# Softplus of the step sizes: one scan with Horner's rule in place of a series of small instructions

## The chip, the cores and the metric

The kernel runs on one core of a Trainium2 chip. The metric is the device time of one execution in microseconds (us); lower is better. Before the change the median of three runs was 1157.11 us (1156.80 to 1157.16).

A core has engines that run their own instruction streams in order and meet at semaphores: PE (TensorE, matmuls; its weight loads are listed as PEld), DVE (VectorE), ACT (ScalarE), POOL (GpSimd) and the queues that issue transfers (SP among them).

## What is computed

Eight images of 1024 tokens with 128 channels go through an attention over the image, a state-space layer (Mamba 2 with 8 heads) and a mixture of eight experts. The change concerns one line of the state-space layer, the step sizes `dt`, 8 numbers for each token:

```python
zxbcdt = jnp.einsum('bld,ed->ble', xn, W_in)
dt = zxbcdt[..., -NHEADS:]
...
dt = jax.nn.softplus(dt + dt_bias)
dA = jnp.exp(dt * -jnp.exp(A_log))
...
state = state * dA_t[:, :, None, None] + (dt_t[:, :, None] * x_t)[..., None] * B_t[:, None, None, :]
y = jnp.einsum('bhpn,bn->bhp', state, C_t)
```

Both versions write softplus(u) as max(u, 0) + log(1 + x) with x = exp(-|u|), which lies between 0 and 1.

## The kernel before, in words

The tokens are cut into 64 tiles of 128 (one for each partition), eight tiles to an image. The first part of the program is a software pipeline over these tiles, one step for each tile (`step(base, i)`, base the first tile of an image, i from 0 to 7). A step holds work of several tiles at once: the attention scores of tile i, the attention output of tile i-1, the projections of a pair of tiles a few places back, the state-space layer of tiles i-6 and i-7, and the routing to the experts of an earlier image. The second part (`slot_groups`) runs the experts over gathered rows. Nothing sorts the work: within each engine the order is that of the code of `step`, written out by hand, and semaphores (`upto`) hold an engine until another has got far enough.

The softplus stands in the even steps (`front_b`), for two tiles at a time, so that its operand is 128 partitions by 2 x 8 = 16 elements. There are 32 such steps, from step i = 4 of the first image to step i = 2 behind the last. What stands around it on each engine, with the lines of the profile:

- DVE takes u from the projection (L1477), makes -|u| (L1491) and, here, max(u, 0) (L1492). It then scales the convolved input by the step sizes of an earlier pair (`XDT`, L1498, behind ACT's copy `GT`, L830).
- ACT makes x = exp(-|u|) (L847, 16 elements).
- DVE computes 2 log-like terms from x: 2 + x (L1503), its reciprocal (L1512), z = x / (2 + x) (L1519), z squared (L1526), and five steps of a polynomial in z squared (L1533 to L1557). The last instruction adds max(u, 0) and writes `DT` (L1559). Each of them waits for the one before it (`Steps.settle`). Other work of the step stands between them where there is any: the reciprocal of the softmax sums (L1509) in every step, and in steps i = 0 and i = 2 the routing of an earlier image (L1239 to L1307).
- Behind `DT` on DVE come, in this order: `M` (L1584, decay times scores, which waits for ACT's `ED`, L854), the attention output `TA` (L1601, behind PE's L574), the residual (L1609, L1614), statistics (L1619 to L1634), in steps i = 4 and i = 6 `QL` (L1209, the low part of the next image's queries, behind ACT's `QH`, L739), then `YO`, `ST` (L1643, L1653).
- At the start of the next, odd, step DVE makes `CT` (L1455) out of PE's cumulative sums (L654, which need `DT`).

PE waits for these in the next steps: L496 (scores) for `QL`, L519 for `CT`, L509 for `ST`; L558 (transpose of the gated output) waits for `YG`, which POOL makes (L1103) from DVE's `Y2`. POOL also multiplies `XW` (L1109) right behind `XDT`, normalises (L1143 to L1150), and writes the rows for the experts (L1165).

## Time and profile before

| | us |
|---|---|
| median of the three runs | 1157.11 |
| span of the profiled execution, first to last instruction | 1156.2 |
| PE busy | 1052.0 (91%) |
| DVE busy | 840.3 (73%) |
| ACT busy | 760.0 (66%) |
| POOL busy | 625.2 (54%) |

The page gives the profiled execution by its span alone; the median of the runs is 0.9 us above it, for what lies before the first and behind the last instruction. A busy share is a mean over the whole span. A row of the timeline has the start and the length of an instruction in us, its engine, its line, its operands (out<-in, partitions by elements) and, in square brackets, how long the engine sat idle before it and what ended that. The granted clock of PE (PEclk) is 1.00 at the full 2.4 GHz and 0.50 at 1.2 GHz.

### The profile page before, as it was taken

To read this page: it belongs to the slowest core of one execution; us is meant where nothing else is said; L and a number is where in the kernel's file an instruction comes from. 1 tells how busy PE (TensorE), PEld (TensorE's weight loads), DVE (VectorE), ACT (ScalarE), POOL (GpSimd) and SP (SyncE) were. 2 spreads that over 40 slices of the span, in tenths; PEclk is the share of its full clock that TensorE was granted. 3 is DMA by queue.
4 is the path that set the end of the run, shared out by engine and by line. 5 is a ranking of instruction groups with operands and counts; after the bars stand their busy time and mean duration, and the time that the engine had idled before them with its cause. 6 is when DMAs were issued, how large, how long until landed. Compare 5 with 4: busy or idle time off the path is not lost.

```text
span 1156.2 us, 28221 instructions
## 1 busy us (share of the span) xinstructions
PE 1052.0 (91%) x7924; PEld 957.2 (83%) x7924; DVE 840.3 (73%) x3054; ACT 760.0 (66%) x1914; POOL 625.2 (54%) x987
## 2 busy tenths in 40 slices
PE   4889999999999999999999999888889999999993
PEld 3678888888887888888888787777788999999893
DVE  3588888988988888898898888877535554444564
ACT  2677677777767867777776776666556666666551
POOL 8123443467557466656655745654755466444442
PEclk9999999999999999999999999989989999999997
DMA  7300000001000100100100000010112222223566
GB/s 216 72 3 29 12 3 30 7 25 41 10 30 10 41 20 12 48 7 26 40 15 25 9 23 11 16 45 28 42 52 64 65 80 80 78 73 101 169 183 186
DMA packets 66405, 58.66 MB, mean 51 GB/s; under 512 B 12869, under 2 KB 56429, under 8 KB 66253
## 3 DMA queue, kind: packets, MB, share of 16 engines
q1 hardware_dynamic: 48237, 34.54, 10.8%
q0 software_dynamic: 8704, 17.97, 4.7%
q10 hardware_dynamic: 9312, 4.33, 1.4%
q8 instruction: 69, 1.13, 0.4%
q14 instruction: 83, 0.68, 0.2%
HBM read 32.67 MB, written 25.21 MB: 50 GB/s over the span
## 4 chain that ended last, share of the span: by engine, by line
PE 47%; issue 17%; DVE 14%; POOL 12%; ACT 4%; DMA 3%; SPq 2%; DVEq 1%; POOLq 0%; ACTq 0%
PE pY L690 6%; PE pX L685 6%; PE pc L519 5%; PE pa L574 3%; PE pb L702 3%; PE pd L702 3%; DVE CV L1449 2%; PE pY L483 2%; DMA GX<-rows_by_expert 2%; POOL rows_by_expert L1165 2%; POOL YG L1103 2%; POOL st L1146 2%; PE pc L523 1%; POOL STE L1094 1%; PE pX L496 1%
## 5 line engine op out<-in xcount | busy, mean ns | idle before, releaser
L1054 POOL DMA_INDIRECT results_by_choice<-YE,DIX x144 | 144.5, 1003 | 147.3 <-ACT YE L948 120.4
L1165 POOL DMA_INDIRECT rows_by_expert<-XA,SL x128 | 148.1, 1157 | 36.8 <-issue 36.2
L1711 DVE TENSOR_TENSOR V<-XT,pY 128x384 f32<-128x384 f32 x132 | 73.1, 554 | 125.6 <-ACT XT L938 117.8
L519 PEld LDWEIGHTS pc<-XDT,M 128*128 128x128 f32 x1024 | 124.1, 193 | 12.9 <-issue 8.9
L1449 DVE SCALAR_TENSOR_TENSOR CV<-XBC,cw,CV 128x256 f32<-128x256 f32 x288 | 129.9, 505 | 0.0
L574 PE MATMUL pa<-V,PT 128*128 128x128 f32 x1024 | 128.9, 280 | 0.7 <-DVE XDT L1498 0.6
L519 PE MATMUL pc<-XDT,M 128*128 128x64 f32 x1024 | 122.9, 273 | 5.3 <-DVE CT L1455 5.3
L574 PEld LDWEIGHTS pa<-V,PT 128*128 128x128 f32 x1024 | 120.7, 193 | 3.4 <-issue 1.3
L1103 POOL TENSOR_TENSOR YG<-Y,SZ 128x256 f32<-128x256 f32 x64 | 46.4, 725 | 142.5 <-DVE Y L1485 128.8
L1460 DVE TENSOR_REDUCE NM<-pX 128x1 f32<-128x1024 f32 x64 | 78.1, 1220 | 48.7 <-PE pX L498 48.6
L930 ACT ACTIVATE XT<-pa 128x128 f32<-128x128 f32 x132 | 36.5, 277 | 106.4 <-PE pa L676 106.3
L821 ACT ACTIVATE PR<-pX,NM 128x1024 f32<-128x1024 f32 x64 | 71.3, 1114 | 42.8 <-DVE NM L1460 42.7
L792 ACT ACTIVATE PT<-pY 128x1024 f32<-128x1024 f32 x64 | 65.5, 1023 | 42.3 <-PE pY L483 42.3
L1584 DVE TENSOR_TENSOR M<-ED,GT 128x1024 f32<-128x1024 f32 x64 | 78.5, 1226 | 13.4 <-ACT ED L854 13.0
L483 PE MATMUL pY<-ident,PR 128*128 128x128 f32 x512 | 68.4, 277 | 1.5 <-ACT PR L821 1.5
L483 PEld LDWEIGHTS pY<-ident,PR 128*128 128x128 f32 x512 | 60.6, 147 | 5.2 <-ACT PR L821 1.9
L938 ACT ACTIVATE XT<-pX 128x384 f32<-128x384 f32 x132 | 64.0, 485 | 1.1 <-PE pX L685 1.1
L854 ACT ACTIVATE ED<-pY 128x1024 f32<-128x1024 f32 x64 | 64.5, 1008 | 0.0
L1094 POOL TENSOR_TENSOR STE<-ST,ETOT 32x256 f32<-32x256 f32 x56 | 39.1, 698 | 43.7 <-DVE ST L1653 43.6
L496 PE MATMUL pX<-QH 128*128 128x512 f32 x128 | 56.2, 439 | 5.9 <-DVE QL L1209 5.9
L685 PE MATMUL pX<-XT,PR 128*128 128x128 f32 (+1 forms) x396 | 55.6, 277 | 2.8 <-ACT XT L930 2.4
L685 PE MATMUL pX<-XT,X 128*128 128x128 f32 (+1 forms) x396 | 55.4, 276 | 1.4 <-ACT XT L930 1.4
(322 smaller groups left out, 3043.3 us busy)
## 6 DMA issues: line engine op xcount, KB each, us to landing
GX<-rows_by_expert SPq DMA_DIRECT2D x144, 65.0 KB
XT<-in_xT_dram SPq DMA_DIRECT2D x8, 512.0 KB, 4.0
X<-in_x_dram SPq DMA_DIRECT2D x16, 256.0 KB, 3.0
out_dram<-T ACTq DMA_DIRECT2D x16, 256.0 KB
results_by_choice<-YE,DIX POOLq DMA_INDIRECT x144
rows_by_expert<-XA,SL POOLq DMA_INDIRECT x128, 2.6
XBC<-results_by_choice SPq DMA_DIRECT2D x8, 256.0 KB, 3.9
XA<-results_by_choice SPq DMA_DIRECT2D x8, 256.0 KB, 5.0
```

The lines of the kernel that those rows point to most:

```text
L483: last = nc.tensor.transpose(pY[:, P * j:P * j + P], PR[:, P * j:P * j + P], ident[:])
L519: mm(pc[:, 64 * h:64 * h + 64], M[:, h, :], XDT[:, e % 2, HD * h:HD * h + 64], start=h == 0, stop=False, skip_group_check=True)
L574: last = mm(pa[:, 0:C], PT[:, P * j:P * j + P], V[:, j, :], start=j == 0, stop=j == NT - 1)
L685: last = mm(pX[0:hn, 512 * par + P * k:512 * par + P * k + P], WS[par][:, 0, h0:h0 + hn], GXT[par], start=True, stop=True, skip_group_chec ...
L821: A(PR[:], pX[:], ACT.Exp, bias=NM[:, i:i + 1], accum_out=RS[:, i:i + 1]).then_inc(s("exp_ready"), 1)
L1054: g.indirect_dma_start(yg, bass.IndirectOffsetOnAxis(ap=DIX[:, slot, :], axis=0), YE[:, slot, :], None).then_inc(s(f"ye{slot}_scattered"), 16)
L1103: g.tensor_tensor(YG[:], Y2[:], SZ[:, (base + e) // 2 % 3, e % 2, :], ALU.mult).then_inc(s("yg_ready"), 1)
L1165: g.indirect_dma_start(xg, bass.IndirectOffsetOnAxis(ap=SL[:, j // NT, j % NT:j % NT + 1], axis=0), XA[:, j // NT, j % NT, :], None).then_ ...
L1449: return stt(CV[:, m, :], XBC[:, m, fo + tap:fo + tap + 256], cw[:, m, tap:tap + 1], CV[:, m, :], ALU.mult, ALU.add)
L1460: v.tensor_reduce(NM[:, i:i + 1], pX[:], AX.X, ALU.max, negate=True).then_inc(s("nm_ready"), 1)
L1584: tt(M[:], ED[:], GT[:, None, :].broadcast_to([P, H, P]), ALU.mult).then_inc(s("m_ready"), 1)
L1711: tt(HT[par].rearrange("p k t -> p (k t)"), SH[:, par, :], pY[:, 512 * par:512 * par + HP3], ALU.mult).then_inc(s("hh_ready"), 1)
```

## The change

Softplus is taken with log(1 + x) = x times a polynomial of degree eight in x, by Horner's rule. ACT writes x nine times for each of the 16 elements (L847 of before; its output is now 128 x 16 x 9) into `XREP`, whose first column of ten holds zero. One scan on DVE runs along 16 x 10 = 160 elements with state = state * XREP + cpow: where XREP is zero, the state begins anew with the highest coefficient, and after nine more elements it is the value for one of the 16. A last instruction adds max(u, 0), takes every tenth element of the scan's output and writes `DT`. POOL fills the constants once at the start, with eleven memsets.

```diff
-    ATANH = [1.0, 0.33333157962211934, 0.20012429465084794, 0.1398064909942622, 0.14087686162896493]
+    LOG1P = [0.9999999403953552, -0.4999949336051941, 0.3331909775733948, -0.2484298199415207, 0.19106005132198334,
+             -0.13663242757320404, 0.07822591066360474, -0.029505213722586632, 0.0052326880395412445]
+    POW = len(LOG1P)
+    LEN = POW + 1
...
-        dts = sb("dts", [P, 10, 2, H])
+        dts = sb("dts", [P, 2, 2, H])
+        XREP, HORNER, cpow = (sb(n, [P, 2 * H, LEN]) for n in ("XREP", "HORNER", "cpow"))
+        flat = lambda a: a[:].rearrange("p a k -> p (a k)")
...
-                    A(dts[:, 2], dts[:, 1], ACT.Exp).then_inc(s("enau_ready"), 2)
+                    A(XREP[:, :, 1:], dts[:, 1].rearrange("p a (h k) -> p (a h) k", k=1).broadcast_to([P, 2 * H, POW]), ACT.Exp).then_inc(s("enau_ready"), 2)
...
             g.iota(iota8[:], [[1, E]], base=0, channel_multiplier=0, **lazy)
+            g.memset(XREP[:, :, 0:1], 0.0)
+            for k, c in enumerate(LOG1P[::-1] + [0.0]):
+                g.memset(cpow[:, :, k:k + 1], c)
...
-                    ts(dts[:, 3], dts[:, 0], 0.0, None, ALU.max)
-                    steps = Steps(dve, "softplus_steps", base, fb, 2, 8)
...
-                if front_b:
-                    upto(dve, "enau_ready", base, fb + 2)
-                    ts(dts[:, 4], dts[:, 2], 2.0, None, ALU.add).then_inc(s("e2_ready"), 2)
...
-                if front_b:
-                    upto(dve, "e2_ready", base, fb + 2)
-                    steps.did(v.reciprocal(dts[:, 9], dts[:, 4]))
...
                 if front_b:
-                    steps.settle()
-                    steps.did(tt(dts[:, 5], dts[:, 2], dts[:, 9], ALU.mult))
+                    upto(dve, "enau_ready", base, fb + 2)
+                    v.tensor_tensor_scan(flat(HORNER), flat(XREP), flat(cpow), 0.0, ALU.mult, ALU.add).then_inc(s("log1p_ready"), 2)
                 if i == 0 and routes:
                     inverse_sums(b)
                 if i == 2 and routes:
                     one_hots(b)
-                if front_b:
-                    steps.settle()
-                    steps.did(tt(dts[:, 6], dts[:, 5], dts[:, 5], ALU.mult))
                 if i == 0 and routes:
                     shares(b)
                 if i == 2 and routes:
                     both_hot(b)
                 if front_b:
-                    steps.settle()
-                    steps.did(ts(dts[:, 7], dts[:, 6], ATANH[4], None, ALU.mult))
+                    upto(dve, "log1p_ready", base, fb + 2)
+                    stt(DT[:, fpar], dts[:, 0], 0.0, HORNER[:, :, POW].rearrange("p (a h) -> p a h", a=2), ALU.max, ALU.add).then_inc(s("dt_ready"), 2)
...
-                    steps.did(stt(dts[:, 7], dts[:, 8], ATANH[0], dts[:, 5], ALU.add, ALU.mult), True)
-                    steps.settle()
-                    stt(DT[:, fpar], dts[:, 7], 2.0, dts[:, 3], ALU.mult, ALU.add).then_inc(s("dt_ready"), 2)
```

The order of PE, ACT and SP is as it was. On DVE the work moves at two kinds of places. The first is an even step without routing (i = 4 or 6). Here DVE's order before, from behind `XDT` to `M`; `dts` holds the terms of the series, `RG` the reciprocal softmax sums:

```order
L1503 TENSOR_SCALAR dts<-dts 128x16
L1509 RECIPROCAL RG<-RS 128x1
L1512 RECIPROCAL dts<-dts 128x16
L1519 TENSOR_TENSOR dts<-dts 128x16
L1526 TENSOR_TENSOR dts<-dts 128x16
L1533 TENSOR_SCALAR dts<-dts 128x16
L1540 SCALAR_TENSOR_TENSOR dts<-dts 128x16
L1547 SCALAR_TENSOR_TENSOR dts<-dts 128x16
L1552 SCALAR_TENSOR_TENSOR dts<-dts 128x16
L1557 SCALAR_TENSOR_TENSOR dts<-dts 128x16
L1559 SCALAR_TENSOR_TENSOR DT<-dts 128x16
L1584 TENSOR_TENSOR M<-ED,GT 128x1024
```

The same place of the changed kernel, from `XDT` on (its own line numbers; the scan is listed under the name of the instruction family that it belongs to):

```order
L1504 TENSOR_TENSOR XDT<-pa,DT 128x256
L1512 RECIPROCAL RG<-RS 128x1
L1519 SCALAR_TENSOR_TENSOR HORNER<-XREP,cpow 128x160
L1530 SCALAR_TENSOR_TENSOR DT<-dts,HORNER 128x16
L1567 TENSOR_TENSOR M<-ED,GT 128x1024
L1584 SCALAR_TENSOR_TENSOR TA<-pa,RG,X 128x128
```

Between `XDT` and `M` stood eleven instructions and stand three. The instruction for max(u, 0), ahead of `XDT`, is gone too.

The second place is a step i = 0 with routing, on DVE (`r` and `PB` are the softmax sums and shares of the routing, `M<-PB` its eight largest shares). Before:

```order
L1512 RECIPROCAL dts<-dts 128x16
L1239 TENSOR_REDUCE r<-PB 128x8
L1519 TENSOR_TENSOR dts<-dts 128x16
L1244 RECIPROCAL r<-r 128x8
L1526 TENSOR_TENSOR dts<-dts 128x16
L1249 TENSOR_TENSOR PB<-PB,r 128x64
L1533 TENSOR_SCALAR dts<-dts 128x16
L1256 MAX M<-PB 128x8 x4
L1540 SCALAR_TENSOR_TENSOR dts<-dts 128x16
```

And in the changed kernel:

```order
L1512 RECIPROCAL RG<-RS 128x1
L1247 TENSOR_REDUCE r<-PB 128x8
L1519 SCALAR_TENSOR_TENSOR HORNER<-XREP,cpow 128x160
L1252 RECIPROCAL r<-r 128x8
L1257 TENSOR_TENSOR PB<-PB,r 128x64
L1530 SCALAR_TENSOR_TENSOR DT<-dts,HORNER 128x16
L1264 MAX M<-PB 128x8 x8
L1567 TENSOR_TENSOR M<-ED,GT 128x1024
```

The routing's own instructions keep their order; the steps of the series that stood between them are gone, and the scan stands where z = x / (2 + x) stood.

## Rows read from the trace of the kernel before

**Rows 1.** The page, engines: busy us (share of the span) xinstructions.

```profile
PE 1052.0 (91%) x7924; PEld 957.2 (83%) x7924; DVE 840.3 (73%) x3054; ACT 760.0 (66%) x1914; POOL 625.2 (54%) x987
```

**Rows 2.** Waits of PE over the span: who <- for whom: us in total, times, longest.

```profile
PE pb L558 <- POOL YG L1103: 24.6, 58, 2.5
...
PE pd L509 <- DVE ST L1653: 7.0, 12, 1.3
PE pX L496 <- DVE QL L1209: 5.9, 10, 2.0
PE pc L519 <- DVE CT L1455: 5.3, 4, 2.4
...
PE pc L654 <- DVE DT L1559: 1.7, 1, 1.7
...
PE pX L433 <- DVE XT L1340: 1.5, 2, 1.4
```

**Rows 3.** Timeline of a step i = 6 without routing, from `XDT` to the next step.

```profile
540.10 0.42 DVE L1498 TENSOR_TENSOR XDT<-pa,DT 128x256 f32<-128x256 f32 x1 [0.46 <-ACT GT L830]
...
540.61 0.62 POOL L1109 TENSOR_TENSOR XW<-XDT,DEC 128x256 f32<-128x256 f32 x1 [0.32 <-DVE XDT L1498]
...
540.73 1.00 ACT L854 ACTIVATE ED<-pY 128x1024 f32<-128x1024 f32 x1
...
542.89 1.23 DVE L1584 TENSOR_TENSOR M<-ED,GT 128x1024 f32<-128x1024 f32 x1
...
544.07 0.69 ACT L739 ACTIVATE QH<-pX,pcol 128x512 fp32r<-128x512 f32 x1 [1.30 <-PE pX L419]
...
545.22 0.75 DVE L1209 SCALAR_TENSOR_TENSOR QL<-pX,pcol,QH 128x512 fp32r<-128x512 f32 x1
...
546.12 0.47 PE L496 MATMUL pX<-QH 128*128 128x512 f32 x1 [0.44 <-DVE QL L1209]
```

**Rows 4.** Groups by line and form: xcount | busy us, mean ns | idle before.

```profile
L1449 DVE SCALAR_TENSOR_TENSOR CV<-XBC,cw,CV 128x256 f32<-128x256 f32 x288 | 129.9, 505 | 0.0
...
L1567 DVE TENSOR_TENSOR R<-CT,C 128x16 f32<-128x16 f32 x32 | 12.9, 404 | 0.8
L1209 DVE SCALAR_TENSOR_TENSOR QL<-pX,pcol,QH 128x512 fp32r<-128x512 f32 x16 | 11.9, 750 | 4.3 <-ACT QH L739 4.3
...
L1519 DVE TENSOR_TENSOR dts<-dts 128x16 f32<-128x16 f32 x32 | 8.8, 274 | 0.6
...
L1526 DVE TENSOR_TENSOR dts<-dts 128x16 f32<-128x16 f32 x32 | 5.5, 173 | 0.6
...
L847 ACT ACTIVATE dts<-dts 128x16 f32<-128x16 f32 x32 | 6.9, 215 | 1.4 <-DVE dts L1491 0.7
```

**Rows 5.** Timeline, PE at the first cumulative sums.

```profile
50.40 0.40 PE L654 MATMUL pc<-DT,tri 128*128 128x16 f32 x2 [1.67 <-DVE DT L1559]
```

**Rows 6.** Timeline, POOL's first work in the pipeline, behind all of its constants.

```profile
36.15 0.19 POOL L1143 TENSOR_SCALAR st<-MV 128x2 f32<-128x2 f32 x1 [9.13 <-DVE MV L1634]
```

**Rows 7.** Timeline, the long waits of PE behind 715 us.

```profile
717.11 1.97 PE L519 MATMUL pc<-XDT,M 128*128 128x64 f32 x16 [1.35 <-DVE CT L1455]
...
740.41 1.97 PE L519 MATMUL pc<-XDT,M 128*128 128x64 f32 x16 [1.23 <-DVE CT L1455]
...
746.38 0.44 PE L558 MATMUL pb<-ident,YG 128*128 128x128 f32 x2 [2.51 <-POOL YG L1103]
...
766.52 2.92 PE L519 MATMUL pc<-XDT,M 128*128 128x64 f32 x16 [2.42 <-DVE CT L1455]
...
790.97 0.30 PE L433 MATMUL pX<-ident,GX 128*128 128x128 f32 x1 [1.35 <-DVE XT L1340]
```

**Rows 8.** Stretches: length, busy us (xinstructions) by engine, PEclk, DMA share, GB/s.

```profile
764.00:766.50 2.50, 0.09 (x1) 0.01 (x1) 2.50 (x12) 2.50 (x8) 2.15 (x2) 1.00 0.19 57
767.30:774.10 6.80, 6.80 (x34) 6.49 (x34) 2.70 (x19) 2.60 (x10) 4.48 (x12) 0.50 0.18 40
...
61.70:66.50 4.80, 2.12 (x14) 1.32 (x13) 4.09 (x14) 3.73 (x10) 0.04 (x1) 1.00 0.00 0
```

More of the change, by code:

```diff
@@ L1537, in step @@
                     both_best(b)
-                if front_b:
-                    steps.settle()
-                    steps.did(stt(dts[:, 8], dts[:, 7], ATANH[3], dts[:, 6], ALU.add, ALU.mult))
                 if i == 0 and routes:
@@ L1544, in step @@
                     not_zero(b)
-                if front_b:
-                    steps.settle()
-                    steps.did(stt(dts[:, 7], dts[:, 8], ATANH[2], dts[:, 6], ALU.add, ALU.mult))
                 if i == 2 and routes:
                     inverse(b)
-                if front_b:
-                    steps.settle()
-                    steps.did(stt(dts[:, 8], dts[:, 7], ATANH[1], dts[:, 6], ALU.add, ALU.mult))
                 if i == 2 and routes:
                     gates(b)
-                if front_b:
-                    steps.settle()
-                    steps.did(stt(dts[:, 7], dts[:, 8], ATANH[0], dts[:, 5], ALU.add, ALU.mult), True)
-                    steps.settle()
-                    stt(DT[:, fpar], dts[:, 7], 2.0, dts[:, 3], ALU.mult, ALU.add).then_inc(s("dt_ready"), 2)
                 if decays:
```

## The prediction

> **What bounds the kernel now.** I first read the engines [rows 1]: PE is busy for 91% of the span, DVE for 73%, so that microseconds saved on DVE are worth nothing in themselves. DVE loses busy time in 32 steps; only what PE waits for at the end of such a step can shorten the program. So the second view is the list of PE's waits [rows 2]. The reader is to sort it by what stands behind the softplus in DVE's order. The largest wait, 24.6 us for `YG`, is a ring of its own: PE's products, DVE's `Y2`, POOL's product, PE again. `Y2` stands ahead of the softplus in DVE's order, so the softplus can't move it. The 7.0 us for `ST` come at the end of odd steps, which hold no softplus; between the two DVE waits for PE's scores, and that wait swallows what it was early. What remains is `QL` (5.9 us, ten times), `CT` (5.3 us, four times), `DT` itself (1.7 us, once) and `XT` (1.5 us, nearly all of it one wait). These 14.4 us are all that the change can touch by way of waits. The third view is the timeline of one step [rows 3], which tells how far DVE can move before another engine holds it.
>
> **Step without routing.** `XDT` ends at 540.52 and `M` starts at 542.89, 2.37 us later [rows 3]; eleven small instructions stand between, ten of them of the series. With the change the reciprocal of the sums, the scan and the last addition are left. No row shows a scan. Its bounds: an instruction of 16 elements takes 173 ns and one of 256 elements 505 ns [rows 4]; 160 elements on the line between would be 0.37 us, the lower end. The upper end is 0.75 us, that of the 512-element `QL` [rows 4], in case each element costs three times as much. I take 0.50 us, that of the 256-element instruction, since every element needs the one before it. The Trainium skill ("DVE: opcode table, instruction layouts, handler registers and perf-mode slots", section 6) says that the scan program "runs at half throughput"; no run here shows that yet, and by it the scan would be an estimated 0.57 us, which leaves the sum as it is.
>
> The scan won't start at once. `XW` on POOL begins 0.09 us behind the end of `XDT` and lasts 0.62 us [rows 3], just where the scan would start. A row shows what that does: L1567, with 16 elements, takes 404 ns on average, and the like L1526 takes 173 ns [rows 4]; L1567 comes right behind `XDT` in the odd steps, L1526 doesn't. L1519, with two tiles read too, is stretched to 274 ns. So I let the scan wait until `XW` ends at 541.23, run to 541.73, and `DT` end at 541.95. `M` would start at about 541.9, 1.0 us earlier than before; `ED` ends at 541.73 and would hold it there anyway. The Trainium skill ("SBUF — State Buffer", the part on the two sides of SBUF) says that a DVE instruction with two SBUF inputs and a GpSimd instruction that reads SBUF lock each other out for a whole instruction, whichever starts first. By that rule it could also be `XW` that waits, 0.5 us; the sum would then be about 0.3 us better at the late waits and 0.4 us worse where POOL is late. I keep the sum.
>
> **ACT and POOL.** ACT's exponential grows from 16 to 144 elements. 215 ns is its price now [rows 4], and `QH` with 512 elements takes 690 ns [rows 3], so 128 more cost 0.12 us. Behind it ACT is idle for 1.30 us ahead of `QH`, which waits for PE [rows 3]: covered, and where that cover is gone it is 0.12 us for each step, 3.8 us in all at worst. POOL's eleven memsets cost one or two microseconds once; POOL is idle for 9.13 us behind them [rows 6]. Nothing.
>
> **What PE gets, place by place.**
> - `QL`. In step i = 6 it starts at 545.22, behind DVE's own backlog; `QH` ended at 544.76 [rows 3]. With DVE 1.0 us earlier it starts at 544.8, and PE's 0.44 us shrinks to some 0.04: 0.40 us. Of the ten waits the one of 2.0 us lies ahead of any softplus. Nine are left with 3.9 us, 0.43 each. One of them follows the first softplus, where PE moves as far as `QL` does; eight times 0.40 is 3.2 us. I take 3.0, for a step in which `QH` itself is late.
> - `DT`. In the first softplus nothing stands between and PE waits 1.67 us [rows 5]. There is no `XW` yet, so the series of 2.3 us becomes 0.8: 1.5 us.
> - `CT`. The four waits [rows 2] are 1.35, 1.23 and 2.42 [rows 7] and a last one of 0.3. At 717.11 the step before has no routing: DVE is up to 1.0 us earlier, I take 0.9. The 0.3 goes whole. The 1.23 at 740.41 is worth nothing: PE next waits 2.51 us for `YG` at 746.38 [rows 7], with POOL late from its own queue, and what PE gains it waits there. At 766.52 the step before is i = 0 with routing. There the routing's instructions filled the pauses of the series, so that DVE saves only issue time: ten instructions at some 0.13 us, less the scan's 0.5 and a part of its wait for `XW`: 0.6 us (0.3 to 1.0).
> - `XT`. The 1.35 us at 790.97 [rows 7] follow a step i = 2 with routing: again 0.6 us.
>
> Sum: 3.0 + 1.5 + 0.9 + 0.3 + 0.6 + 0.6 = 6.9 us.
>
> **The clock.** Behind the wait of 2.42 us PE ran at half clock from 767.3 to 774.1, 6.8 us for 34 instructions; in the stretch ahead it was busy for 0.09 of 2.50 us [rows 8]. At 61.7 to 66.5 PE was idle for 2.7 of 4.8 us, in two parts, and kept the full clock [rows 8]. With the wait at 766.52 cut to 1.8 us I think it likelier that the clock stays. 6.8 us at half clock are 3.4 at full; not all of it counts, since `YG` and `XN` come from POOL's queue, which doesn't get faster. I take 2.0 us (0 to 3.4). So 8.9 us in all. The span of 1156.2 becomes 1147.3; with the 0.9 us that lie around it, 1148.2 against the median of 1157.1.
>
> **The rivals.**
> - The clock falls all the same. Then the 2.0 us stay away: 1150.2. For it: the wait is still long, and the half-clock stretch may begin for other reasons.
> - More is given back: the clock also stays up around 791, or one of the waits for `ST` (longest 1.3 against a mean of 0.6 [rows 2]) shrinks too. About 2.5 us more: 1145.7.
> - A wait takes the place of the one removed. PE gains 0.40 us at `QL`, and the next wait of the same step, for `YG`, grows by as much, because POOL has its own queue; 746.38 shows one such place. Then the 3.0 us go, and the clock's 2.0: 1153.2. Against it: in the step that follows `QL` POOL gets its `Y2` out of PE's own products, and is idle ahead of it most of the time (58 waits of PE at 24.6 us, 0.42 each, the length of the ring).
> - The change does nothing that is seen: PE's busy time is what counts and DVE had slack everywhere but at the start: 1155.6.
> - Slower: the scan is the bound. If an element has to wait for the one before it through the whole engine, the cost is by element: at 17 ns, a tenth of a small instruction's 173 ns [rows 4], 160 of them are 2.7 us. It decides from 1.5 us on: `M` then starts no earlier than now (541.23 + 1.5 + 0.2). At 2.7 us DVE is 1.2 us later in every even step; in the sixteen steps without routing the QL-like waits follow at once, so 16 x 1.0 us, and 1.0 more at the start: about 1174. Against it: no row of DVE has such a price by element; 1024 elements take 1.23 us in `M` [rows 3].
>
> **How the numbers follow.** Forecast 1148.2 (1146.9 to 1149.4 by the bounds of the scan and the terms): 0.43. Clock falls: 0.22. More: 0.10. Wait in its place: 0.13. Nothing seen: 0.07. Slower: 0.05. A measurement of this kernel tells a change from none at about 0.2%, 2.3 us, that is below 1154.8 and above 1159.4. The first four are faster, 0.88, of which I leave 0.02 to the fifth: faster 0.86, within 0.2% 0.09, slower 0.05. The range from 1145.0 to 1153.4 leaves out the last two and the tails.
>
> **What would show it.** In the changed profile: one scan of 0.4 to 0.75 us in each even step, with `XW` beside or ahead of it; `M` 1 us nearer to `XDT`, in step with the end of `ED`; PE's wait for `QL` down from 5.9 to about 2.8 us, most of it at the start and none over 0.1 behind 100 us but one; the wait for `DT` gone or under 0.3; for `CT` near 3 us with the one at 740 small and the one for `YG` behind it longer; PE's clock at 1.00 from 767 to 774. Wrong it would be if `ED` or `QH` moved later with ACT's longer exponential, if the wait for `YG` grew over 26 us, or if the scan took over 1.5 us.

## The result, and the profile after

The changed kernel takes 1156.01 us (median of 20 runs), beside 1158.28 us for the kernel before (20 runs): a ratio of 0.9978, with a 95% interval from 0.9968 to 0.9988. That is 0.22% faster, some 2.5 us (1.4 to 3.7 by the interval): small, but clear of no change. The forecast was 1148.2 us, the range 1145.0 to 1153.4: the time lies above the range. Between the two profiled executions the span fell from 1156.2 to 1152.8 us, by 3.4.

The engines on the page after; columns as in [rows 1]:

```profile
PE 1047.1 (91%) x7924; PEld 955.6 (83%) x7924; DVE 819.1 (71%) x2766; ACT 760.6 (66%) x1914; POOL 648.7 (56%) x998
```

DVE lost 288 instructions and 21 us of busy time, as meant. But POOL is busy for 23.5 us more, and the eleven memsets that the change gave it are 0.6 of that. That is the first sign of what happened. Waits of PE over the span, beside [rows 2] (line numbers of the changed kernel: L563 was L558, L514 was L509, L501 was L496, L524 was L519):

```profile
PE pb L563 <- POOL YG L1111: 32.2, 58, 4.4
...
PE pd L514 <- DVE ST L1636: 7.7, 13, 1.2
...
PE pX L501 <- DVE QL L1217: 3.7, 4, 2.0
...
PE pc L524 <- DVE CT L1463: 2.4, 3, 1.6
```

`QL` fell from 5.9 to 3.7 us, `CT` from 5.3 to 2.4, and `DT` from 1.7 to 0.3: the waits behind the softplus did shrink. The wait for `YG`, which the prediction called a ring that the softplus can't move, grew from 24.6 to 32.2 us, and its longest from 2.5 to 4.4.

The timeline of the step that [rows 3] shows, after the change:

```profile
541.00 0.42 DVE L1504 TENSOR_TENSOR XDT<-pa,DT 128x256 f32<-128x256 f32 x1 [0.55 <-ACT GT L835]
...
541.41 0.49 DVE L1519 TENSOR_TENSOR_SCAN HORNER<-XREP,cpow 128x160 f32<-128x160 f32 x1
...
541.50 0.81 POOL L1117 TENSOR_TENSOR XW<-XDT,DEC 128x256 f32<-128x256 f32 x1 [0.32 <-DVE XDT L1504]
...
542.66 1.23 DVE L1567 TENSOR_TENSOR M<-ED,GT 128x1024 f32<-128x1024 f32 x1 [0.30 <-ACT ED L859]
542.67 1.64 POOL L1128 TENSOR_TENSOR RY<-RY,mhalf 128x1 f32<-128x1 f32 x1
...
545.76 0.75 DVE L1217 SCALAR_TENSOR_TENSOR QL<-pX,pcol,QH 128x512 fp32r<-128x512 f32 x1 [0.34 <-ACT QH L744]
```

The step is what was forecast: a scan of 0.49 us, `M` 1.24 us behind the end of `XDT` (2.37 before) and held by `ED`, `QL` held by `QH`. New is the row under `M`. POOL's power of `RY`, one element for each partition, takes 1.64 us and ends 0.42 us behind `M`. The groups (the two lines of before follow the four of after):

```profile
L1457 DVE SCALAR_TENSOR_TENSOR CV<-XBC,cw,CV 128x256 f32<-128x256 f32 x288 | 137.2, 530 | 0.1
...
L1128 POOL TENSOR_TENSOR RY<-RY,mhalf 128x1 f32<-128x1 f32 x64 | 54.8, 857 | 5.3
L1117 POOL TENSOR_TENSOR XW<-XDT,DEC 128x256 f32<-128x256 f32 x64 | 47.1, 736 | 23.3 <-DVE XDT L1504 22.9
...
L1519 DVE TENSOR_TENSOR_SCAN HORNER<-XREP,cpow 128x160 f32<-128x160 f32 x32 | 15.6, 487 | 0.4 <-ACT XREP L852 0.4
```

```profile
L1120 POOL TENSOR_TENSOR RY<-RY,mhalf 128x1 f32<-128x1 f32 x64 | 37.7, 589 | 5.3
L1109 POOL TENSOR_TENSOR XW<-XDT,DEC 128x256 f32<-128x256 f32 x64 | 39.6, 619 | 27.9 <-DVE XDT L1498 27.6
```

The power went from 589 to 857 ns on average, 17.1 us in sum: 16 of the 64 take more than 1 us, none did before. `XW` went from 619 to 736 ns, 7.5 us. These two make 24.6 us, and with the memsets' 0.6 more than POOL's whole 23.5; the rest of POOL, taken together, became a little shorter. A convolution instruction (L1457, L1449 before) went from 505 to 530 ns [rows 4], though the change doesn't touch it. In the trace of before 7 of the 288 take over 0.6 us, together 8.2 us more than the 0.478 us of one alone; in the trace of after it is 21 of them, with 15.1 us.

Laid side by side step by step, the two traces show where the time went (sums of the change of step length, in us; a step is counted from the first of PE's L483 to that of the next, and "full" are those from 82 to 689 us):

| steps | change |
|---|---|
| the first seven (first softplus -1.37, first `QL` behind one -0.42) | -1.73 |
| full steps i = 7 (where `QL` stood) | -0.19 |
| full steps i = 0 | -1.13 |
| full steps i = 3 and i = 5 | +0.58 |
| full steps i = 4 | +2.08 |
| the last four before 735 us (`CT` at 717 us: -1.02) | -1.42 |
| i = 7 of the last image, 735 to 753 us | +0.89 |
| everything behind it (`CT` -0.8, `XT` -0.4; the rest isn't separated) | -2.22 |
| other and rounding | -0.23 |
| sum | -3.37 |

In i = 0 the wait for `ST` fell by 0.13 us in most steps, which was not forecast. Some 3.5 us were lost, most of them within the steps. Two places show how. First the start of an odd step i = 3, after the change. `CV` are three convolution instructions in a row, `YG` waits for `Y`:

```profile
501.44 1.68 DVE L1457 SCALAR_TENSOR_TENSOR CV<-XBC,cw,CV 128x256 f32<-128x256 f32 x3
...
501.65 0.79 POOL L1102 TENSOR_TENSOR STE<-ST,ETOT 32x256 f32<-32x256 f32 x1
...
503.53 0.73 POOL L1111 TENSOR_TENSOR YG<-Y,SZ 128x256 f32<-128x256 f32 x1 [1.09 <-DVE Y L1493]
```

And the same place before:

```profile
501.46 1.26 DVE L1449 SCALAR_TENSOR_TENSOR CV<-XBC,cw,CV 128x256 f32<-128x256 f32 x3
501.58 0.41 POOL L1148 TENSOR_SCALAR st<-st 128x2 f32<-128x2 f32 x1 [0.20 <-POOL st L1146]
...
502.75 0.61 POOL L1094 TENSOR_TENSOR STE<-ST,ETOT 32x256 f32<-32x256 f32 x1
```

Before, POOL's short normalisation (L1148 to L1150, 0.19 us each when alone) met the convolutions and lost, and `STE` came behind them. After, the last `MV` leaves DVE 0.4 us earlier, counted from the start of step i = 3, POOL is nearly done with the normalisation when the convolutions begin, and it is `STE` that meets them. Now the convolutions lose 0.42 us, and behind them `Y` and `YG`.

The second place is the end of a step i = 3, after and then before. `X` is POOL's addition of a bias of the experts to half an image of inputs, which runs at the ends of the steps i = 3 and i = 7 (fourteen times in the loop):

```profile
507.55 2.91 DVE L1457 SCALAR_TENSOR_TENSOR CV<-XBC,cw,CV 128x256 f32<-128x256 f32 x3
...
508.88 1.29 POOL L1170 TENSOR_TENSOR X<-X,b2b 128x512 f32<-128x512 f32 x1
```

```profile
509.50 1.62 DVE L1449 SCALAR_TENSOR_TENSOR CV<-XBC,cw,CV 128x256 f32<-128x256 f32 x1
509.55 1.29 POOL L1162 TENSOR_TENSOR X<-X,b2b 128x512 f32<-128x512 f32 x1
```

In both kernels a convolution meets the bias. Three of them take 2.91 us after (1.27 to 1.31 where nothing is met); the one that is met takes 2.11 us by the single records, against 1.62 before. PE's wait for `ST` in the step behind, 0.41 to 0.43 us in three steps i = 4 of before, is 1.1 to 1.2 us in the same three after.

### The profile page after: what moved, and what is told of

The parts are those of the page before. It is cut to its first block, busy times and chain, and to the rows that moved or that the text cites. A ratio compares the mean times of both kernels' runs of the same rounds, so it can differ in the third digit from the quotient of the medians.

```text
span 1152.8 us, 27912 instructions
## 1 busy us (share of the span) xinstructions
PE 1047.1 (91%) x7924; PEld 955.6 (83%) x7924; DVE 819.1 (71%) x2766; ACT 760.6 (66%) x1914; POOL 648.7 (56%) x998
## 3 DMA queue, kind: packets, MB, share of 16 engines
q8 instruction: 69, 1.13, 0.4%
## 4 chain that ended last, share of the span: by engine, by line
PE 49%; POOL 17%; issue 16%; DVE 9%; ACT 4%; DMA 3%; SPq 1%; ACTq 0%; DVEq 0%; POOLq 0%
PE pY L695 7%; PE pX L690 7%; PE pc L524 5%; PE pa L579 4%; POOL rows_by_expert L1173 3%; PE pd L707 3%; PE pb L707 3%; POOL RY L1128 3%; DVE CV L1457 2%; PE pY L488 2%; DMA GX<-rows_by_expert 2%; POOL YG L1111 2%; PE pc L528 1%; PE pX L429 1%; POOL st L1154 1%
## 5 line engine op out<-in xcount | busy, mean ns | idle before, releaser
L1457 DVE SCALAR_TENSOR_TENSOR CV<-XBC,cw,CV 128x256 f32<-128x256 f32 x288 | 137.2, 530 | 0.1
L524 PEld LDWEIGHTS pc<-XDT,M 128*128 128x128 f32 x1024 | 124.6, 193 | 7.9 <-issue 3.3
L524 PE MATMUL pc<-XDT,M 128*128 128x64 f32 x1024 | 122.4, 273 | 2.4 <-DVE CT L1463 2.4
L1117 POOL TENSOR_TENSOR XW<-XDT,DEC 128x256 f32<-128x256 f32 x64 | 47.1, 736 | 23.3 <-DVE XDT L1504 22.9
L501 PE MATMUL pX<-QH 128*128 128x512 f32 x128 | 55.6, 434 | 4.4 <-DVE QL L1217 3.7
```

The costliest lines, as they stand in the source:

```text
L524: mm(pc[:, 64 * h:64 * h + 64], M[:, h, :], XDT[:, e % 2, HD * h:HD * h + 64], start=h == 0, stop=False, skip_group_check=True)
L1457: return stt(CV[:, m, :], XBC[:, m, fo + tap:fo + tap + 256], cw[:, m, tap:tap + 1], CV[:, m, :], ALU.mult, ALU.add)
```

## The experiments

Two theories run through the experiments. Theory A: DVE and POOL shut each other out, and the change made DVE early enough to meet other POOL instructions than before; each of three meetings gave back a part of the gain. Theory B, in several forms: nothing is lost to meetings, PE simply has no more to gain, or POOL's chain is late anyway.

### One meeting taken away: `STE`

```diff
+                def decayed_state():
                     if k % NT != 0:
                         upto(pool, "st_ready", base, k)
...
+                if there(base, k) and i % 2 == 0:
+                    decayed_state()
...
                     g.tensor_tensor(v3(XW), v3(XDT[:, k % 2, :]), b3(DEC), ALU.mult).then_inc(s("xw_ready"), 1)
+                if there(base, k) and i % 2 == 1:
+                    decayed_state()
```

> The changed kernel with one edit: in odd steps POOL's multiply of the state, `STE`, stands behind `XW` and no longer ahead of `YG`. Theory A (VectorE is early at the end of the even steps, so POOL's `STE` now meets convolution tap 2 of the odd steps, which takes 0.79 to 0.83 us there in place of 0.48 and makes `Y2` and `YG` late): that convolution falls back to about 0.48 us, TensorE's wait for `YG` falls from 0.83 to about 0.37 us in the steps i=3 and from 0.75 to about 0.42 us in i=5, from 32.2 us in all to about 25; a step gets 0.12 to 0.2 us shorter, some 2 us in all: ratio to the kernel before about 0.996, against 0.9978 of the changed kernel. Theory B (what VectorE gained is lost because TensorE has no more to gain in a step, whatever meets on the two engines): the wait for `YG` stays near 32 us or turns up at another line, ratio 0.998.

Ratio 0.9995 (0.9978 to 1.0013): no gain. Waits of PE:

```profile
PE pb L563 <- POOL YG L1114: 26.4, 58, 3.8
PE pd L514 <- DVE ST L1641: 11.3, 13, 1.6
```

Half of the expectation came true: `YG` fell from 32.2 to 26.4 us, in steps i = 3 from 0.83 to 0.45, in i = 5 from 0.75 to 0.42. The other half failed: `ST` took it, 7.7 to 11.3. A full step i = 3 became 0.27 to 0.37 us shorter, and in five of the six the i = 4 behind it became 0.33 to 0.55 us longer, by an `ST` that hangs on the bias; i = 0 lost 0.2 to 0.3. So the meeting with `STE` is real, and worth nothing while the next meeting stands behind it.

### DVE made late again, in two of four even steps

```diff
+                if i in (2, 4) and front_b:
+                    v.tensor_reduce(padded[:], onesb[:, 0:1].broadcast_to([P, 1100]), AX.X, ALU.max)
```

> The changed kernel with a reduction of 1100 equal elements (some 1.15 us of VectorE, with one operand) between `DT` and `M` in the steps i=2 and i=4, so that VectorE is as late there as before, while i=6 keeps its gain. Theory A (the earliness of i=2 and i=4 is what makes POOL and VectorE meet in i=3 and i=5): the wait for `YG` in i=3 and i=5 falls back to 0.37 and 0.42 us, the wait for `ST` in i=4 from 1.2 to about 0.43 us, `QL` of i=7 stays gone; the 1.0 us at `CT` (717 us) comes back. Sum about 2.5 us less than the changed kernel although VectorE has some 18 us more to do: ratio 0.9957. Theory B (nothing is lost to meetings): more work on VectorE can't make it shorter, ratio 0.998 or above.

Ratio 1.0043 (1.0027 to 1.0059): slower, against theory A's sum. Waits of PE:

```profile
PE pb L564 <- POOL YG L1112: 27.9, 58, 4.4
...
PE pc L525 <- DVE CT L1464: 7.8, 9, 1.6
```

`YG` went back to 0.39 us in i = 3 and 0.42 in i = 5, as expected of A. But the reduction took 1.29 us, and in a routed step i = 2 that is more than the change had freed there: `CT` in i = 3 came 0.80 to 0.97 us late in each of six steps, where the kernel before waits 0.3 us in one. Another 4.6 us against the changed kernel went in the first nine steps. The reduction was too coarse an instrument; it shows only that the meeting with `STE` follows DVE's time. Of the one with the bias it decides less: the wait for `ST` in i = 4 fell to 0.41 us in three steps and was 1.3 in two.

### The other meeting taken away: the bias

```diff
+                if base == 0:
                     g.tensor_tensor(X[:, 4 * h:4 * h + 4, :], ..., b2b..., ALU.add).then_inc(s("x_biased"), 4)
+                else:
+                    pool.sem_inc(s("x_biased"), 4)
```

> The changed kernel without the addition of the second MLP bias to `X` in the steps from the second batch on (POOL's 128x512 pieces of 1.29 us in i=3 and i=7; the result lacks that bias). Theory A: convolution tap 0 of i=3, 2.11 us where POOL's bias piece meets it, falls to about 0.5 us, and the wait for `ST` in i=4 (1.2 us) to nothing; in i=0 `SX` falls from 1.6 us, and the waits for `YG` (0.62) and `CTP` (0.21) to 0.32 and 0. Some 0.5 us in each of 6 steps i=0 and 0.4 to 1.2 us in each of 7 steps i=4: 6 to 8 us less than the changed kernel, ratio 0.991 to 0.993. Theory B: POOL's bias is off the path, ratio 0.998.

> The kernel before without the same additions of the bias (the result lacks it). Theory A: the bias piece of i=3 costs less here, 0.43 us at `ST` in i=4 (1.62 us of convolution tap 0), and as much in i=0: some 5 us less than the kernel before, ratio 0.9955; so that the changed kernel without the bias is ahead of this one by some 3 to 4 us, where with the bias it is ahead by 2.5. Theory B: ratio 1.000.

Ratios 0.9888 (0.9864 to 0.9911) and 0.9921 (0.9894 to 0.9948). PE's wait for `ST`, without the bias, in the changed kernel and in the kernel before:

```profile
PE pd L514 <- DVE ST L1639: 2.7, 6, 0.5
```

```profile
PE pd L509 <- DVE ST L1656: 3.6, 6, 0.6
```

The bias costs 10.0 us of span in the changed kernel (1152.8 to 1142.8) and 8.7 in the kernel before (1156.2 to 1147.5), where 6 to 8 and about 5 were expected. So most of its price is paid in both kernels, and the change added 1.3 us to it. Without the bias the change is worth 4.7 us by the spans and 4.2 by the medians (3 to 4 expected), loosely known, since the nine runs of the kernel before lie between 1142.8 and 1157.0 us. The step-by-step difference of the two kernels without it has no loss in i = 4 any more (+0.01 in place of +2.08), but that of i = 3 and i = 5 stays (+0.52): two separate meetings. And i = 7 of the last image is still longer, +2.06.

### The bias kept, and put elsewhere

```diff
                     g.tensor_tensor(RY[:, 1, 0:1], RY[:, 0, 0:1], mhalf[:, 0:1], ALU.pow).then_inc(s("ry_ready"), 1)
+                if i in (0, 2) and there(base, 0) and base > 0:
+                    bias_x(base, i // 2)
...
-                if i == 7 and there(base, NT):
-                    bias_x(base + NT, 0)
-                if i == 3 and there(base, 0) and base > 0:
-                    bias_x(base, 1)
```

> The changed kernel with nothing left out, and POOL's two additions of the bias to `X` moved from the ends of i=7 and i=3 to i=0 and i=2, right behind the power of `RY`, where VectorE has finished `M` and until the next convolution (some 5.7 us later) runs no instruction with two operands in SBUF. Theory A: the same times as without the bias in the loop (ratio 0.9888): convolution tap 0 of i=3 at 0.48 us in place of 2.11, the wait for `ST` in i=4 and the waits for `CTP` in i=0 gone, span about 1143 us, ratio 0.988 to 0.990. Theory B (a POOL instruction of 1.29 us costs as much wherever it stands, as POOL's chain then ends later): ratio about 0.998, with the wait for `YG` in i=1 and i=3 up by 0.5 us or more.

> The kernel before with the same move of the bias and nothing else. Theory A: as without the bias, span about 1147.5 us, ratio 0.992; so the change of the softplus is worth 4 to 5 us by the spans once the bias is out of the way, in place of 3.4. Theory B: ratio 1.000.

Ratios 0.9961 (0.9945 to 0.9977) and 1.0004 (0.9993 to 1.0016): both fell short of theory A's number. The timeline says why; the bias met something else. In the kernel before it met the series itself: a step of the series of 128x16, at most 0.25 us before, took up to 1.32, and PE's wait for `CT` rose from 5.3 to 9.0 us. In the changed kernel there is no series. First i = 0, then i = 2 of the changed kernel with the bias moved:

```profile
467.90 1.27 POOL L1168 TENSOR_TENSOR X<-X,b2b 128x512 f32<-128x512 f32 x1
468.02 2.23 DVE L1565 TENSOR_TENSOR M<-ED,GT 128x1024 f32<-128x1024 f32 x1
...
492.25 1.26 POOL L1168 TENSOR_TENSOR X<-X,b2b 128x512 f32<-128x512 f32 x1
492.28 1.26 DVE L1302 TENSOR_SCALAR TOK<-TOK 128x8 f32<-128x8 f32 x1
```

In these two steps the routing makes `M` late, so that "behind the power of `RY`" was ahead of `M`. `M` took 2.23 us in place of 1.21, and an addition of a constant to eight elements 1.26 us in place of 0.16. The expectation had the rule right and the place wrong.

> The changed kernel with the bias moved and POOL's `STE` behind `XW` in odd steps. Theory A: both meetings are gone at once; the wait for `YG` in i=3, i=5 and i=7 falls to 0.36 to 0.44 us (0.34 us in each of 7 steps i=3, 0.29 in each of 6 steps i=5, 0.1 to 0.35 in each of 8 steps i=7: about 5.5 us), of which the wait for `ST` in i=0 takes 0.24 us six times back: about 4 us less than with the bias moved alone, ratio 0.985. Theory B (what `YG` gives, `ST` takes, as it did with `STE` moved alone, 7.7 to 11.3 us): the wait for `ST` grows by as much as `YG` falls, ratio as with the bias moved alone.

Ratio 0.9952 (0.9937 to 0.9968). `YG` fell from 30.2 to 24.2 us, `ST` rose from 2.8 to 4.4: the gain of 4.4 us in sum stands in part in the spans (1150.7 to 1147.7, 3.0) and less in the medians (1152.62 to 1151.19). The ratio is far from the 0.985 expected and overlaps with that of the bias moved alone.

> As the last, and in even steps VectorE's `M` waits until POOL's power of `RY` is done (in the changed kernel both start within 0.01 us and the power takes 1.64 us in place of 0.56). Theory A: the power takes 0.56 us, `M` starts 0.5 us later in even steps (8.9 in place of 8.4 us into the step) and still ends before TensorE needs it; POOL is 1.1 us earlier at the end of the last i=6, and the wait for `YG` at i=7 of the last batch (4.4 us) falls to about 3; ratio 0.001 to 0.0015 below the last. Theory B (the late power is covered everywhere, and a later `M` costs): the `QL` waits of i=7 come back in part (0.2 us each), no gain, or 1 us more.

```diff
+                    if i in (0, 2, 4, 6) and there(base, e):
+                        upto(dve, "ry_ready", base, e + 1)
                     tt(M[:], ED[:], ...)
```

Ratio 0.9978 (0.9965 to 0.9991), 2.7 us slower than the last by the medians. The power was freed (0.56 us), but `M` then met the POOL instruction behind it (0.22 us when alone):

```profile
726.84 1.23 DVE L1572 TENSOR_TENSOR M<-ED,GT 128x1024 f32<-128x1024 f32 x1 [1.01 <-POOL RY L1133]
726.96 1.18 POOL L1076 TENSOR_SCALAR rs<-MV 128x7 f32<-128x7 f32 x1
```

The wait for `YG` in i = 7 of the last image went only from 3.83 to 3.44 us. All the waits for `YG` together went from 24.2 to 23.8, no more than this one, so that the longer power, met in 16 steps, costs PE nothing in the others.

Then the bias once more, behind `M` itself, with `STE` behind `XW` in odd steps as before; both moves together are called the cleared kernel from here on:

```diff
                 if i in (0, 2) and there(base, 0) and base > 0:
+                    upto(pool, "m_ready", base, k + 1)
                     bias_x(base, i // 2)
```

> The changed kernel with the bias moved to i=0 and i=2 once more, now behind VectorE's `M` (POOL waits for it), and `STE` behind `XW` in odd steps. Before, the bias stood behind the power of `RY`, which in these two steps comes before `M`, so that `M` (2.23 us in i=0) and a step of the routing in i=2 (1.26 us) met it. Theory A (the cost lies in what POOL's piece meets, not in the piece): nothing with two operands runs on VectorE there, `M` of i=0 falls to 1.22 us, the wait for `CT` of i=3 (0.62 us, six times) goes; the wait for `ST` stays at 4.4 us, for `YG` at about 24; span 1139 to 1142 us, ratio 0.985 to 0.988. Theory B (the piece makes POOL's chain late wherever it stands): the wait for `YG` in i=1 and i=3 grows by 0.4 us or more, ratio 0.995 as with the bias behind `RY`.

> The same two moves in the kernel before, whose VectorE is about 1 us later in each even step. Theory A: its `STE` met no convolution, so only the bias brings anything: ratio 0.992, as without the bias in the loop; the change of the softplus is then worth 5 to 8 us between the two cleared kernels in place of the 2.5 between the kernels as they are. Theory B: the change is worth the same 2.5 us there.

Ratios 0.9905 (0.9887 to 0.9923) and 0.9955 (0.9936 to 0.9974). From the cleared changed kernel, with the convolutions of the cleared kernel before at the end:

```profile
PE pb L563 <- POOL YG L1114: 25.1, 58, 3.9
...
PE pd L514 <- DVE ST L1640: 4.4, 6, 0.7
```

```profile
L1461 DVE SCALAR_TENSOR_TENSOR CV<-XBC,cw,CV 128x256 f32<-128x256 f32 x288 | 121.9, 478 | 0.1
```

```profile
L1453 DVE SCALAR_TENSOR_TENSOR CV<-XBC,cw,CV 128x256 f32<-128x256 f32 x288 | 121.7, 478 | 0.0
```

No convolution is held any more in either: 478 ns, against 530 and 505. `M` in i = 0 takes 1.21 us. The ratio is at 0.99 and not at 0.985 to 0.988, but this kernel, with nothing left out, is some 11 us faster than the kernel before by the medians (1146.10 against 1156.85) and beats both. The time of the two cleared kernels differs by 0.9905 / 0.9955 = 0.9950, about 5.8 us (5.4 by the spans, 1149.5 to 1144.1, and 5.1 by the medians): the change of the softplus is worth about double what it is worth between the kernels as they are. The means of the five and seven runs are 5.5 us apart, known to some 2.3 either way (an estimate from the scatter of the runs). By steps: first seven with the head -1.73, i = 7 -1.38, i = 3 and i = 5 -2.57, the last four -1.61, i = 7 of the last image +1.79, the rest +0.14. What i = 3 and i = 5 gain stands in no list of waits: in two of these steps laid side by side, PE starts L519 (of before) 0.14 us earlier in i = 3 and its scores (L496) 0.17 us earlier in i = 5, pauses too short to be listed.

### What shuts out what

> The changed kernel in its own order, with two POOL instructions replaced by forms with one SBUF operand: `STE` is a half of `ST` in place of its product with the decay, and the bias pieces of the loop copy `X` in place of adding the bias (the result lacks both). Theory A (VectorE and POOL shut each other out where both run forms with two SBUF operands, not where they merely run at once): POOL's `STE` still overlaps convolution tap 2 of the odd steps, which takes 0.48 us all the same; convolution tap 0 of i=3 falls from 2.11 to 0.48 us beside a POOL instruction of 0.6 to 1.3 us; waits for `YG` about 26 and for `ST` 3 to 4 us, span 1138 to 1142 us, ratio about 0.985. Theory B (any POOL instruction on SBUF slows VectorE there): convolutions of 0.8 and 2.1 us, ratio 0.998.

> The changed kernel with the bias pieces of the loop replaced by POOL writing 640 zeros of 2 bytes to each partition of an unused tile: no SBUF operand is read there (the result lacks the bias). With two operands convolution tap 0 of i=3 took 2.11 us beside a piece of 1.29, with one operand (a copy of 0.76 us) 0.82. Theory A (it is reading that the two engines can't do at once): convolution tap 0 takes 0.48 us whenever the write falls on it, the wait for `ST` in i=4 is gone, ratio about 0.989, as without the bias (0.9888). Theory B (any POOL instruction on SBUF holds VectorE's two-operand forms for its own length): the convolution takes about 0.48 us more than the write's length, 0.8 us or more, ratio 0.990 to 0.993.

With POOL's forms of one operand (which leave out the decay and the bias) the ratio is 0.9890 (0.9872 to 0.9909), with POOL writing only it is 0.9898 (0.9877 to 0.9919). One operand, the starts and ends of a step i = 3, then the write:

```profile
495.11 1.45 DVE L1460 SCALAR_TENSOR_TENSOR CV<-XBC,cw,CV 128x256 f32<-128x256 f32 x3
...
495.33 0.57 POOL L1102 TENSOR_SCALAR STE<-ST 32x256 f32<-32x256 f32 x1
...
501.07 1.62 DVE L1460 SCALAR_TENSOR_TENSOR CV<-XBC,cw,CV 128x256 f32<-128x256 f32 x3
502.40 0.76 POOL L1173 TENSOR_SCALAR X<-X 128x512 f32<-128x512 f32 x1
```

```profile
502.92 1.27 DVE L1461 SCALAR_TENSOR_TENSOR CV<-XBC,cw,CV 128x256 f32<-128x256 f32 x3
504.23 0.65 POOL L1174 MEMSET blank<- 128x640 bf16 x1
...
598.85 1.26 DVE L1461 SCALAR_TENSOR_TENSOR CV<-XBC,cw,CV 128x256 f32<-128x256 f32 x3
598.86 0.65 POOL L1174 MEMSET blank<- 128x640 bf16 x1
```

Theory A as it was written for the first of these fell: POOL need not read two operands to hold a convolution. With one operand three convolutions still take 1.45 and 1.62 us. They lose less than beside two operands (1.68 and 2.91), and the POOL instructions are shorter (0.57 and 0.76 us in place of 0.79 and 1.29); no run separates the length from the number of operands. With no operand read they take 1.27 us, as when alone. In the step of the first write shown, its record starts just behind the end of the convolutions. In others, as in the second, it lies on them by the records: two convolutions beside it keep their 0.47 to 0.48 us, where the bias that began 0.05 us behind a convolution made it 1.62.

The Trainium skill ("SBUF — State Buffer", "Who interferes with whom") says that a DVE instruction with two SBUF inputs contends with a GpSimd instruction that reads SBUF, "not with one that only writes it". The three runs agree: 2.91, 1.62 and 1.26 us for three convolutions beside two, one and no operand. The Trainium skill also says there that `tensor_scalar` can take the shared ports in a faster mode; the 1.26 us of `TOK` above, which has one input, agree with that, though no run here shows in which mode it ran. What the prediction took over, that whichever starts first locks the other out for a whole instruction, doesn't fit all of these traces: the convolution of 2.11 us starts 0.54 us ahead of the bias, and a power of POOL that has begun doesn't hold `M` (next section).

### i = 7 of the last image

> The cleared changed kernel (bias behind `M`, `STE` late) with a single reduction of about 1.15 us on VectorE between `DT` and `M` in step i=6 of the last batch alone, so that `M` starts behind POOL's power of `RY` there, as in the kernel before. Theory A (the 3.85 us at `YG` in i=7 of the last batch come from this one meeting: the power takes 1.64 us in place of 0.56, the scatters behind it and ScalarE's `XA` behind these follow): the power falls to 0.56 us, `XW` to 0.62, the wait for `YG` from 3.85 to 0.4 to 0.8, with 1.2 at `CT` in its place; step i=7 of the last batch takes 15.7 to 16.0 us in place of 17.5; span 1.5 to 1.8 us shorter, ratio about 0.989. Theory B (POOL's chain is late there for another reason, and more work on VectorE can't help): step i=7 stays at 17.5 us or grows, ratio 0.990 to 0.992.

> As the last (the cleared changed kernel, one reduction ahead of `M` in step i=6 of the last batch), with 1300 elements in place of 970, about 1.5 us. With 1.15 us `M` began at 9.12 us into the step and met the next POOL instruction of two operands, `L1068`, which took 1.16 us in place of 0.22; with 1.5 us `M` begins at about 9.45, behind the start of the 1.5 us power `L1069`, as in the kernel before (9.56 behind 9.38), which suffered nothing. Theory A: POOL's chain is 1.1 us earlier, the wait for `YG` at i=7 of the last batch falls from 3.4 to 0.4 to 0.8 us (1.2 at `CT` in its place), the step to about 15.8 us in place of 17.4. Theory B (the meeting isn't the cause): the step stays at 17.4 us or more.

> As the last two, with 1500 elements, about 1.7 us, ahead of `M` in step i=6 of the last batch. With 1.5 us `M` began at 9.47, just ahead of POOL's `L1069` (9.56), which took 2.46 us in place of 1.50; so each time `M` met the next POOL instruction. With 1.7 us `M` begins at about 9.68, behind the start of `L1069` as in the kernel before. Theory A: `L1069` takes 1.5 us, POOL's chain ends 1 us earlier than in the cleared kernel without the reduction, the wait for `YG` at i=7 of the last batch falls from 3.0 to below 1.0 us and the step from 17.4 to 15.7 to 16.2 us. Theory B: with `L1069` free of `M` the step still takes 17.2 us or more, so the lateness has another cause.

```diff
+                if i == 6 and base == TILES - NT:
+                    v.tensor_reduce(padded[:], onesb[:, 0:1].broadcast_to([P, 970]), AX.X, ALU.max)     # then 1300, 1500
```

Ratios 0.9895 (0.9872 to 0.9918), 0.9878 (0.9856 to 0.9900), 0.9886 (0.9867 to 0.9905); they can't be told apart by time, so the traces decide. `M` and the POOL instruction that it met, with 970, 1300 and 1500 elements (L1077 and L1078 here are the L1068 and L1069 of the expectations, which count as the kernel before does):

```profile
722.91 1.21 DVE L1574 TENSOR_TENSOR M<-ED,GT 128x1024 f32<-128x1024 f32 x1
723.05 1.15 POOL L1077 TENSOR_SCALAR rs<-MV 128x7 f32<-128x7 f32 x1
```

```profile
723.29 1.21 DVE L1574 TENSOR_TENSOR M<-ED,GT 128x1024 f32<-128x1024 f32 x1
723.38 2.47 POOL L1078 TENSOR_TENSOR rs<-rs,mhalf 128x7 f32<-128x7 f32 x1
```

```profile
722.63 1.49 POOL L1078 TENSOR_TENSOR rs<-rs,mhalf 128x7 f32<-128x7 f32 x1
722.75 1.21 DVE L1574 TENSOR_TENSOR M<-ED,GT 128x1024 f32<-128x1024 f32 x1
```

Where `M` comes first, the next POOL instruction is held until about its end: 1.15 us in place of 0.22, 2.47 in place of 1.49. Where this power has begun, both take their own time. So it is in the steps i = 5 too, where `M` starts 0.42 to 0.45 us behind POOL's power of `RY` (0.55 us) and takes 1.22. That isn't so of every POOL instruction: the bias that began 0.12 us ahead of `M` (at 467.90 above) made it 2.23. Why the powers differ from the bias is open. With the first two the wait for `YG` fell from 3.85 us only to 3.44 and 2.96, and the step from 17.52 to 17.40 and 17.37 us. Only in the third is POOL's chain free: `YG` fell to 0.86 us, while `CT` went from 0.48 to 1.33, and the step to 16.71 us, not to 16.2 or less. So the meeting explains the wait and 0.8 of the 1.8 us that this step is longer than in the cleared kernel before (15.73 us), and more work for DVE made the step shorter. The rest is open: the wait at `CT` grew by 0.85 us, and PE ran at half clock (0.50) for 6.8 us there in place of 3.4.

## Why the prediction was wrong

- **The price of the scan** was right: 0.49 us, taken at 0.50. By the half throughput of the Trainium skill ("DVE: opcode table, instruction layouts, handler registers and perf-mode slots", section 6) it was an estimated 0.57; the trace is below that. The slower rival, a scan as the bound, is out. ACT's exponential grew by 0.11 us (322 ns against 215), taken at 0.12, and was covered.
- **The scan and `XW`**: the order was wrong, without harm: the scan began ahead of `XW`, and it was `XW` that grew, 0.62 to 0.81 us.
- **`DT`** was right: 1.5 forecast, 1.37 measured at the step, the wait 1.67 down to 0.28.
- **`QL`** was right as a wait and wrong as a gain, and it was the largest term of the sum. Of eight waits six went, but the steps i = 7 became only 0.6 us shorter in all (0.19 in the full steps, 0.42 in the first), and one i = 5 with such a wait 0.24, not 3.0. `YG` in the same steps grew from 0.43 to 0.58 or 0.8. Between the two cleared kernels, where nothing holds a convolution, the full steps i = 7 gain 1.38 us, near the 1.7 that their waits for `QL` lose there; so 3.0 was too much even so.
- **`CT` and `XT`**: at 717 us 1.02 of 0.9, at 689 us 0.20 of 0.3, at 766 us 0.8 of 0.6, `XT` 0.4 of 0.6. Right in sum (2.4 us each).
- **`CT` at 740 us** was set at nothing, "what PE gains it waits there". It became a loss of 0.9 us (1.8 to 2.1 in the pairs cleared or without the bias), since POOL's chain didn't stay as late as it was; `M` made it 1.1 us later at the power of `RY`.
- **What was not in the sum** is the step that failed: under "ACT and POOL" POOL was set at "Nothing", the ring of `YG` was one that "the softplus can't move", and of `ST` it said that DVE's wait for PE's scores "swallows what it was early". That DVE and POOL hold each other up was in the prediction, but it was applied to the one instruction that is new, the scan, and not to what the rest of DVE and POOL meet when DVE comes up to 1 us earlier. Three meetings were lost: `STE` and a convolution (i = 3, 5, 7), the bias and a convolution (i = 4, 2.08 us more), `RY` and `M` (i = 7 of the last image, 0.89 us). They cost 3.5 us together (0.58, 2.08 and 0.89). Of the 5.5 us by which the spans' 3.4 fall short of the forecast 8.9, 2.4 more are the gain at `QL` that stayed away, in part for the same `STE`, and 2.0 the clock; 1.1 in i = 0 and 1.0 behind the last i = 7 came without being forecast, and small terms make up the rest. The prediction named a wait for `YG` over 26 us as what would prove it wrong; it was 32.2.
- **The clock**: the 2.0 us never came. PE ran at half clock from 765.5 to 775.7 us, 10.2 us in place of the 6.8 of [rows 8]:

```profile
765.50:775.70 10.20, 9.13 (x42) 8.19 (x42) 5.17 (x29) 4.18 (x14) 5.81 (x13) 0.50 0.13 33
```

  The wait ahead of it had shrunk from 2.4 to 1.6 us, near the 1.8 forecast. In 13 of the 17 profiles of this study a stretch of 6.8 to 10.2 us at half clock begins 12.8 to 14.4 us behind the start of the last i = 0, and the other four have one of 3.4 to 10.2 us within 18 us of it. Cutting that one wait didn't decide it. In return the 3.4 us at half clock around 791 us are gone, so that the sum is about nothing; the first rival, the clock falls all the same, was right in this.
- **The rivals.** Of the rivals, the nearest in what it describes is "a wait takes the place of the one removed", 1153.2: its wait (`YG`) and its engine (POOL) are right. Its mechanism, POOL's own queue, is not: POOL was held by DVE, and DVE by POOL. "Nothing seen", 1155.6, names the nearest number of all, but half of the waits named went. Without the meetings the sum comes out nearer, in part by luck: between the two cleared kernels the steps ahead of the last i = 7 gave 7.3 us, where the terms for these steps were 5.7; but 2.6 of the 7.3 lie in i = 3 and i = 5, where the sum had little, and `QL` gave less than its 3.0. Then 1.8 were lost at the last meeting, and of the 1.2 forecast behind it nothing is left.

## What to carry to other kernels

An engine that gets faster also moves: for each DVE instruction of two SBUF inputs, and for one like `TOK` with a single input, ask what runs on the other engine within the time that the change saves, and what it will meet then. The mean of instructions that the change doesn't touch, and the busy time of an engine that got no work, tell of meetings that no list of waits names (here 478, 505 and 530 ns, and POOL's 23.5 us). Here a long POOL instruction belonged behind `M`, DVE's last two-operand instruction before the next convolutions, with a semaphore to make sure. And taking one meeting away can be worth nothing while the next stands behind it, as with `STE` alone; taking both away made the span of the changed kernel 8.7 us shorter.

## What was not expected of the hardware

- A POOL instruction on one element for each partition (`RY`'s power, 0.56 us) takes 1.64 us when a 1.23 us DVE instruction starts within 0.01 us of it. A power that has begun (L1078, 1.49 us) isn't hurt by an `M` that starts 0.12 us later, nor `M` by it, while a bias piece that began 0.12 us ahead of `M` made it 2.23 us.
- The loser waits longer than the winner's record: a convolution of 0.48 us took 2.11 beside a bias piece whose record has 1.29 and starts 0.54 us later. Alone it would have ended 0.06 us ahead of that record, so that by the records POOL held it before its own record starts, and the order of the records' starts doesn't tell who waits.
- A DVE instruction on eight elements with a single input took 1.26 us in place of 0.16 beside POOL's bias.
- Left open: why the ratio of the cleared kernel is 0.9905, when 0.985 to 0.988 was expected from its waits; what lies behind the start of the last i = 0 takes 400.2 to 405.5 us in the 17 profiles, and no run separates the loads of gathered rows from the clock there.
